# Graph kernel: the last stage's edge groups in consecutive rounds, and the inverse counts spread by TensorE in the middle stage

### Which function is being tuned?

```python
def sage_conv(x, src, dst, num_nodes, W_l, b_l, W_r):
    msg = x[src]
    agg = jax.ops.segment_sum(msg, dst, num_segments=num_nodes)
    cnt = jax.ops.segment_sum(jnp.ones((src.shape[0],), x.dtype), dst, num_segments=num_nodes)
    mean = agg / jnp.maximum(cnt, 1.0)[:, None]
    out = mean @ W_l.T + b_l + x @ W_r.T
    norm = jnp.linalg.norm(out, axis=-1, keepdims=True)
    return out / jnp.maximum(norm, EPS)
...
    # _L0_gnn_ref: h = [x, segment_sum(edge_attr, dst), u]; two layers with relu and layer norm; a third linear layer
    # _L1_gnn_ref: h = relu(sage_conv(x, ...)); h = relu(sage_conv(h, ...))
    x = _layernorm(x + _L0_gnn_ref(x, edge_attr_128, ..., edge_index, batch0), axis=-1)
    x = _layernorm(x + _L1_gnn_ref(x, edge_index, ...), axis=-1)
    return x
```

### Which lines change?

The last stage's schedule is now 47 node groups, the tail, and 25 edge groups in consecutive rounds. Slots of two-deep rings are chosen by the ordinal of the edge group (`turn`), and r2 has three slots. The inverse counts are split once, in the first stage, into three bf16 parts that are kept in SBUF (`inv3`); in the middle stage a matmul with a selecting matrix (`pick3`) spreads a group's counts over 128 partitions of the PSUM bank that the group uses later. The last stage still loads them from DRAM.

```diff
--- before.py
+++ after.py
@@ build
-    LEAD = (rest - 1) // 3
-    late = ["node"] * (rest - 1 - 3 * LEAD) + ["tail"]
-    late += ["none"] * (2 * EG - len(late))
-    phase3 = Schedule(["node"] * (3 * LEAD) + [k for d in range(EG) for k in (late[2 * d], late[2 * d + 1], "edge")])
+    phase3 = Schedule(["node"] * (rest - 1) + ["tail"] + ["edge"] * EG)
...
+        inv3 = sb("inv3", [96, G], BF16)
+        pick3 = sb("pick3", [96, 32], BF16)
...
+        inv_parts = wide[:, 20 * G:21 * G + G // 2].bitcast(BF16).rearrange("p (a n) -> p a n", a=3)
+        inv_left = wide[:, 22 * G:23 * G]
...
-        r2 = sb("r2", [P, 2, G])
+        r2 = sb("r2", [P, 3, G])
@@ setup on GpSimd
+                nc.gpsimd.memset(inv3[:, :], 0.0).then_inc(pick_ready, 1)
+                nc.gpsimd.memset(pick3[:, :], 0.0).then_inc(pick_ready, 1)
+                for part in range(3):
+                    pool.wait_ge(pick_ready, 2 + part)
+                    nc.gpsimd.affine_select(out=pick3[:, :], in_=pick3[:, :], compare_op=ALU.not_equal, fill=1.0,
+                                            base=32 * part, pattern=[[1, 32]], channel_multiplier=-1).then_inc(pick_ready, 1)
@@ first stage, sync engine, round 9
-                        sp.wait_ge(counts_inverted, 1)
+                        sp.wait_ge(parts_ready, 1)
                         sp.dma_start(inv_line, span_g[0:EG, :]).then_inc(counts_moved, 16)
+                        sp.wait_ge(pick_ready, 5)
+                        for part in range(3):
+                            sp.dma_start(inv3[32 * part:32 * part + EG, :], inv_parts[0:EG, part]).then_inc(counts_moved, 16)
@@ first stage, vector engine
-                        V.reciprocal(span_g, span_g).then_inc(counts_inverted, 1)
+                        link(V.reciprocal(span_g, span_g))
+                        by_place = span_g[0:EG].rearrange("p (i j) -> p j i", j=J)
+                        part = [inv_parts[0:EG, k].rearrange("p (j i) -> p j i", j=J) for k in range(3)]
+                        left = inv_left[0:EG].rearrange("p (j i) -> p j i", j=J)
+                        link(V.tensor_copy(part[0], by_place))
+                        link(V.tensor_tensor(left, by_place, part[0], ALU.subtract))
+                        link(V.tensor_copy(part[1], left))
+                        link(V.tensor_tensor(left, left, part[1], ALU.subtract))
+                        V.tensor_copy(part[2], left).then_inc(parts_ready, 1)
@@ sage_phase (in all places (n % 6) // 3 becomes turn(n))
+            def turn(n):
+                return (up(n, "edge") - 1) % 2
+            def r2_slot(n):
+                return n % 3 if res_e else turn(n)
...
-                                e = (n % 6) // 3
-                                at.wait(sp, mean_done, lambda i: up(i, "edge") - 2)
-                                sp.dma_start(inv_count[:, e, :], inv_line.rearrange("(g a) n -> g a n", a=1)[g].to_broadcast([P, G])
-                                             ).then_inc(counts_in[e], 16)
+                                e = turn(n)
+                                if res_e:
+                                    at.wait(sp, mean_done, lambda i: up(i, "edge") - 2)
+                                    sp.dma_start(inv_count[:, e, :], inv_line.rearrange("(g a) n -> g a n", a=1)[g].to_broadcast([P, G])
+                                                 ).then_inc(counts_in[e], 16)
@@ sage_phase, tensor engine, after the transposes of the messages
+                            if not res_e:
+                                at.wait(pe, u_done, lambda i: up(i - 5))
+                                g = at.value(lambda i: up(i + 1, "edge") - 1)
+                                pe.matmul(bank[2 + n % 6][:, :], pick3[:, bass.ds(g, 1)].to_broadcast([96, P]), inv3[:, :],
+                                          start=True, stop=True).then_inc(counts_spread, 1)
...
-                                    mm = pe.matmul(zb[:, j * F:(j + 1) * F], r2[:, (n % 6) // 3, j * F:(j + 1) * F], wl_e,
+                                    mm = pe.matmul(zb[:, j * F:(j + 1) * F], r2[:, r2_slot(n), j * F:(j + 1) * F], wl_e,
@@ sage_phase, vector engine
-                                                 0.0 if at.i < 2 else aggT[:, 1 - e, G - 1:G], ALU.mult, ALU.add).then_inc(sums_done, 1)
+                                                 0.0 if up(at.i + 1, "edge") == 1 else aggT[:, 1 - e, G - 1:G], ALU.mult, ALU.add).then_inc(sums_done, 1)
...
-                            at.wait(dve, z_ready, lambda i: up(i - 5))
+                            at.wait(dve, z_ready, (lambda i: up(i - 2)) if res_e else (lambda i: up(i - 5)))
                             at.wait(dve, sums_done, lambda i: up(i + 1, "edge"))
-                            at.wait(dve, counts_in[e], lambda i: 16 * ((up(i + 1, "edge") + 1) // 2))
-                            V.tensor_tensor(r2[:, e, :].rearrange("p (j i) -> p j i", j=J),
+                            if res_e:
+                                at.wait(dve, counts_in[e], lambda i: 16 * ((up(i + 1, "edge") + 1) // 2))
+                                inverse = inv_count[:, e, :].rearrange("p (i j) -> p j i", j=J)
+                            else:
+                                at.wait(dve, counts_spread, lambda i: up(i + 1, "edge"))
+                                inverse = bank[2 + (at.i + 1) % 6][:, :].rearrange("p (j i) -> p j i", j=J)
+                            V.tensor_tensor(r2[:, r2_slot(at.i + 1), :].rearrange("p (j i) -> p j i", j=J),
                                             aggT[:, e, :].rearrange("p (i j) -> p j i", j=J),
-                                            inv_count[:, e, :].rearrange("p (i j) -> p j i", j=J), ALU.mult).then_inc(mean_done, 1)
+                                            inverse, ALU.mult).then_inc(mean_done, 1)
```

More of the change, by code:

```diff
@@ L275, in build @@
         groups_in = sem("groups_in")
+        pick_ready, parts_ready = sem("pick_ready"), sem("parts_ready")
         same_ready, same_lined = sem("same_ready"), sem("same_lined")
@@ L470, in build @@
         link_s = sem("link_s")
-        counts_moved, counts_inverted = sem("counts_moved"), sem("counts_inverted")
+        counts_moved = sem("counts_moved")
         RANKED = 3 * EG - 1 + 5
@@ L545, in _ @@
                 run_phase(sp, S, DEPTH1 + 2, body)
-                sp.wait_ge(counts_moved, 16)
+                sp.wait_ge(counts_moved, 16 * 4)
                 for s in range(3):
@@ L888, in sage_phase @@
             u_done, raw_ready, sum_done, normed = sem(f"{name}_u"), sem(f"{name}_raw_stats"), sem(f"{name}_sum"), sem(f"{name}_normed")
-            idx_copied = sem(f"{name}_idx_copied")
+            idx_copied, counts_spread = sem(f"{name}_idx_copied"), sem(f"{name}_counts_spread")
             stored = [sem(f"{name}_stored{s}") for s in range(3)]
@@ L954, in body @@
                             g = at.value(lambda i: up(i - STORE, "edge") - 1)
-                            sp.dma_start(edge_rows(h1_table, g), z2[:, (n % 6) // 3].rearrange("p j f -> p (j f)")).then_inc(stored[n % 3], 16)
+                            sp.dma_start(edge_rows(h1_table, g), z2[:, turn(n)].rearrange("p j f -> p (j f)")).then_inc(stored[n % 3], 16)
                     run_phase(sp, S, STORE, body)
@@ L1066, in body @@
                             z = bank[2 + n % 6][:, :].rearrange("p (j f) -> p j f", j=J)
-                            u = z if full else z2[:, (n % 6) // 3]
+                            u = z if full else z2[:, turn(n)]
                             if not full:
@@ L1089, in body @@
                         if S.kind(at.i + 1) == "edge":
-                            e = ((at.i + 1) % 6) // 3
+                            e = turn(at.i + 1)
                             at.wait(dve, msg_turned, lambda i: up(i + 1, "edge"))
@@ L1109, in indices @@
                     def indices(at, ahead):
-                        e = ((at.i + ahead) % 6) // 3
+                        e = turn(at.i + ahead)
                         g = at.value(lambda i: up(i + ahead, "edge") - 1)
```

### What did one profiled run look like?

The page is one execution under the profiler, slowest core; times in us unless marked ns, Lnnn a source line. Parts: engine busy times, 40 slices in busy tenths (PEclk is TensorE's granted clock), DMA queues, the critical chain, the costliest instruction groups (busy, mean ns, idle before and its releaser), DMA issues. The chain is left out here.

```text
span 1514.7 us, 37179 instructions
## 1 busy us (share of the span) xinstructions
PE 1230.6 (81%) x9235; PEld 1107.8 (73%) x9260; DVE 1036.9 (68%) x3100; ACT 1091.4 (72%) x4266; POOL 834.4 (55%) x842
## 2 busy tenths in 40 slices
PE   1799999999999999999996789989587776454552
PEld 0699999999999999999995667777455554344441
DVE  3688888888888898778785477777355563444442
ACT  0367777777777789999998599999699993333332
POOL 2277777777777665565564655543377703333333
PEclk9999999999999999999999799999799997878786
DMA  4344434444344333434433799998699962323230
GB/s 112 103 131 133 136 135 135 135 138 131 126 138 138 118 127 126 146 127 143 136 118 114 227 290 295 289 289 288 205 291 297 296 206 77 102 88 101 93 98 28
DMA packets 142051, 242.61 MB, mean 160 GB/s; under 512 B 29766, under 2 KB 31816, under 8 KB 141846
## 3 DMA queue, kind: packets, MB, share of 16 engines
q1 hardware_dynamic: 129173, 216.85, 43.4%
q0 software_dynamic: 12800, 24.85, 6.4%
HBM read 146.47 MB, written 96.54 MB: 160 GB/s over the span
## 5 line engine op out<-in xcount | busy, mean ns | idle before, releaser
L857 POOL TENSOR_TENSOR x<-v,ln_raw 128x512 f32<-128x512 f32 x123 | 128.9, 1048 | 201.3 <-DVE inv L766 199.9
L1035 ACT ACTIVATE junk<-bank 128x128 f32<-128x128 f32 x592 | 179.9, 443 | 69.7 <-PE bank L1004 69.7
L1145 POOL DMA_INDIRECT out_dram<-results,out_idx x100 | 98.5, 985 | 196.8 <-ACT results L1045 121.9
L1001 PE MATMUL bank<-wbuf,x1T 128*128 128x128 f32 x1184 | 202.6, 297 | 0.0
L999 PE MATMUL bank<-bias_rows,ones 96*128 96x512 bf16 x148 | 61.5, 416 | 164.8 <-ACT results L1045 115.0
L1001 PEld LDWEIGHTS bank<-wbuf,x1T 128*128 128x128 f32 x1184 | 190.3, 213 | 6.5 <-issue 0.3
L733 DVE BATCH_NORM_STATS2 ln_raw<-results 128x6 f32<-128x256 f32 x492 | 182.4, 418 | 3.7 <-ACT results L687 3.7
L1045 ACT ACTIVATE x<-bank,nmean,inv 128x128 f32<-128x128 f32 x392 | 173.8, 734 | 2.5 <-DVE nmean L1083 2.5
L865 POOL TENSOR_TENSOR xb<-xg,bias 128x512 f32<-128x512 f32 x123 | 159.5, 1297 | 7.9 <-PE bank L602 7.9
L1035 ACT ACTIVATION_READ_ACCUMULATOR junk<-bank 128x1 f32 x592 | 158.3, 374 | 0.0
L782 DVE SCALAR_TENSOR_TENSOR v<-bank,inv,xb 128x128 f32<-128x128 f32 x492 | 137.9, 343 | 28.3 <-PE bank L609 27.8
(11 more groups left out here) (162 smaller groups left out, 3491.2 us busy)
## 6 DMA issues: line engine op xcount, KB each, us to landing
x_table<-x SPq DMA_DIRECT2D x122, 256.0 KB, 2.1
h_table<-results SPq DMA_DIRECT2D x122, 256.0 KB, 2.1
rows<-h_table SPq DMA_DIRECT2D x122, 256.0 KB
xg<-x_table SPq DMA_DIRECT2D x122, 256.0 KB, 3.4
xg<-in_x_dram SPq DMA_DIRECT2D x97, 256.0 KB, 2.7
out_dram<-x SPq DMA_DIRECT2D x97, 256.0 KB, 3.9
inv_count<-inv_line SPq DMA_DIRECT2D x50, 256.0 KB, 4.1
rows<-x_table SPq DMA_DIRECT2D x25, 256.0 KB
```

What stands on the lines that cost most here:

```text
L857: Q.tensor_tensor(x1[:, n % 3], v3[:, n % 2], on_rows(ln_part(1 - at.i % 2, 1)[:, 2]), ALU.subtract).then_inc(x1_centred, 1)
L1001: mm = pe.matmul(zb[:, j * F:(j + 1) * F], x1T[:, n % 2, j * F:(j + 1) * F], wr_e if edge else wr1, start=False, stop=j == J - 1 and not edge)
L1035: nc.scalar.activation(junk[:, j, :], bank[2 + n % 6][:, j * F:(j + 1) * F], ACT.Square, accum_out=ssq[:, n % 2, j:j + 1]).then_inc(ssq_re ...
```

### How fast was the old version?

| what | value |
| --- | --- |
| median time | 1513.22 us |
| the profiled execution | 1516.82 us, its span 1514.7 us |
| busy over the span | PE 1230.6 (81%), DVE 1036.9 (68%), ACT 1091.4 (72%), POOL 834.4 (55%) |
| 900 to 1000 us (middle stage) | PE 89.74, DVE 74.19, ACT 93.73 us busy; DMA share 0.93; granted TensorE clock 1.00 |
| 1120 to 1200 us (node rounds of the last stage) | 25 copies to x1T; PE 64.15, DVE 42.67, ACT 80.00 us busy; DMA share 0.92; clock 1.00 |
| 1300 to 1350 us (edge groups of the last stage) | PE 26.99, DVE 20.60, ACT 18.75, POOL 18.69 us busy; DMA share 0.31; clock 0.76 |

### What was predicted before the run?

GpSimd's scatters were taken to bound the last stage at 5.2 us a round: first scatter at 1263 us, plus 130, plus 10, a span of 1403; with -3, +2 and -1.5 us for other terms, 1401 us, range 1382 to 1432.

### What happened to the run time?

New time over old: 0.9274, so faster.

The kernel takes 1403.56 us (median of four runs, 1402.26 to 1405.14), against 1513.15 us before: a ratio of 0.9274, 95% interval 0.9258 to 0.9290. The profiled execution took 1402.26 us with a span of 1400.4 us.

A forecast was written before the change was run, and what follows sets the result against it.

The forecast's parts named there:

- The stage was bound by latency: Last stage before the change: no engine full, PE busy 26.99 of 50 us, edge groups 10.6 us apart.
- The round: 5.2 us, GpSimd's four scatters setting the pace: Last stage, consecutive edge groups: four scatters starting 1.3 us apart make GpSimd set a round of 5.2 us.
- TensorE's clock: Last stage: PE's work per edge group, 5.7 us at a granted clock of 0.76, about 4.3 at full clock.
- The scatters end last: End of the last stage: first scatter at 1263 us, then 130 us, then 10; the other chain gives 1389.
- The middle stage: -3 us for 25 vanished loads: Middle stage: 25 loads of 256 KB vanish, against a matmul and a PE wait per edge group: -3 us.
- The first stage: +2 us for the vector copies that split the counts: First stage: the added vector copies cost +2 us.
- From span to time: -1.5 us: Whole kernel: the time is put 1.5 us below the span.
- The way to the other side: Last stage's edge groups stay 10.6 us apart, new PE wait costs 1 us in 25 groups: 1543 us; slower given 0.03.

### Why was the prediction right in its sum, and where three steps missed?

The forecast was 1401 us and the kernel took 1403.56 us. **The cause is the schedule of the last stage.** With the schedule alone, and the inverse counts loaded from DRAM as before, the kernel took 1400.83 us; with the spread by TensorE alone and the old schedule it took 1518.81 us, 1.0021 (1.0012 to 1.0031) of before. Consecutive rounds brought the edge groups from 10.6 us apart to 3.92, and the kernel then ended with GpSimd's scatters.

*The stage was bound by latency*, the engines waiting for each other and none of them full. This held. Before, edge groups came 10.6 us apart with PE busy 27 of 50 us. In consecutive rounds they come (1324.57 - 1230.44) / 24 = 3.92 us apart, with PE busy 30.00 of 30 us and DVE 28.75. What the latency consisted of was settled in part. Edge groups in every third round use only two of the six PSUM banks, so TensorE waited for the normalisation of the group two before, 80.9 us in 16 groups. With the old schedule, but all six banks in turn and ScalarE and VectorE unrolled for it, that wait disappeared, and the interval fell only to 9.2 us: TensorE then waited 3.2 us for each group's own operand, held up by a chain of residual sum, bn_stats, scan, mean product, square root and copy. The Trainium skill, "Perfetto Trace Analysis", section "Matmul Optimizations", asks to make use of all 8 PSUM banks; the run with six in place of two agrees that more banks help, its span being 31.9 us below that with the spread and the old schedule, and shows that this would not have been enough.

*The round: 5.2 us, GpSimd's four scatters setting the pace.* This step missed. Each edge group's result has a place of its own in `results`, so nothing in the rounds waits for a scatter; GpSimd doesn't slow the engines, it falls behind them. The rounds took 3.92 us, and the last edge group's copy to x1T came at 1324.57 us, not at 1356. The work per group had been put at 4.3 us for PE and 4.4 for DVE, from busy shares of before; measured, PE has at most 3.92 us, DVE 28.75 / 30 x 3.92 = 3.8 us. Part of DVE's difference are the two empty rounds before, each with its own reciprocal of 0.2 us, which the estimate counted in.

*TensorE's clock.* The estimate took PE's work from a granted clock of 0.76 to full clock, and so it came: 1.00, the level of 2.4 GHz, in the new edge stage, where PE has no gaps. The 0.76 of before was a mean of both levels: in steps of 2 us PE did nothing from 1310 to 1312 us, the clock was 0.50, the level of 1.2 GHz, from 1314 to 1316 while PE was busy throughout, and 1.00 from 1316 to 1318. The Trainium skill, "TensorE: Matmul & The Clock Gate", section "What's actually happening", says that the throttled state is the default and that activity releases it; the trace agrees, with 0.76 at 27 of 50 us busy and 1.00 at 30.00 of 30. What the clock alone is worth here wasn't tried.

*The scatters end last.* This step made the sum, and it held. It put the first scatter at 1263 us, then 130 us for 100 scatters, then 10 us to the end. Measured: the first began at 1260.32 us, the last 128.25 us later at 1388.57, and the span ended 11.8 us after that, at 1400.4. The other engines had finished at 1342.5 us. That the first term came so near was luck in part. The first scatter waits for the last stores of node rows, and the prediction put it five and a half rounds of 5.2 us and a landing behind the first edge group's copy. Measured, the last of these stores was issued at 1254.64 us (timeline of SyncE in the kernel after), 24.2 us or 6.2 rounds of 3.92 us behind that copy, and the scatter began 5.7 us later: the rounds were taken too long, and their number and the landing too small.

```profile
1254.64 0.37 SPq L975 DMA_DIRECT2D out_dram<-x  x1
```

That the scatters' number sets the end, and not the rounds, was shown by taking half of them away: the span fell by 44.0 us to 1356.4, although the rounds ended 3.4 us later. Behind the first scatter the error in the round lay off the path that ends last. Ahead of it the round counts: 6.2 rounds of 5.2 us would have begun the scatters 8 us later, by an estimate from these numbers. The Trainium skill, "Perfetto Trace Analysis", section "What "DMA-bound" means", lists an issuing engine's track that is solid with slices as a limit of its own, besides the DMA engines; the trace agrees: from 1350 to 1375 us POOL is busy 19.22 us with 0.30 us between two scatters, and the DMA share is 0.14.

*The middle stage: -3 us for 25 vanished loads.* This missed. The stage, from its first copy to x1T to that of the last stage, lasted 243.7 us in the two traces with the loads (before, and the schedule alone) and 242.7, 243.2, 243.7 and 244.9 us in the four with the spread: no gain outside the scatter of the traces. The DMA share did fall, from 0.93 to 0.82 between 900 and 1000 us, but hardly anything had been waiting for those loads. In the kernel before, the product waited for them twice in the whole stage, from 840 to 1080 us, 0.7 us in all, and once from 900 to 1000 us (engine and line, what it waited for: us, times, longest):

```profile
DVE r L1100 <- DMA inv_count<-inv_line: 0.3, 1, 0.3
```

ACT was busy 93.73 of these 100 us before and is busy 93.26 after. A busy share of the DMA engines was taken for a bound.

*The first stage: +2 us for the vector copies that split the counts.* This was about right in size. The middle stage's first copy came at 838.0 and 836.8 us in the two traces without the spread and at 839.5 to 840.9 us in the four with it, 3 us later on average. The five added operations take DVE 3.3 us, from the end of the reciprocal to the end of the last cast (timeline of DVE in the kernel after):

```profile
49.18 3.35 DVE L764 RECIPROCAL results<-results 128x512 f32<-128x512 f32 x1
52.57 0.62 DVE L768 CAST results<-results 25x512 bf16<-25x512 f32 x1
...
55.47 0.41 DVE L772 CAST results<-results 25x512 bf16<-25x512 f32 x1
```

That fits the 3 us, but no run separates these operations from the three loads and the setup on GpSimd that came with them. It is a cost that the spread doesn't earn back: the schedule without it ran in 1400.83 us.

*From span to time: -1.5 us.* This missed. The forecast span, with the terms of the two other stages, was 1402 us, and the measured one 1400.4. The prediction then took off 1.5 us, the median before (1513.22 us) against the span of the profiled execution (1514.7 us), which are two different executions. That profiled execution itself took 1516.82 us, 2.1 more than its span; after the change the profiled execution took 1.9 us more than its span, and the median lies 3.2 above that span. So this term had the wrong sign and was 4.7 us off, and the span, put 1.6 us too high, took a part of that back.

*The way to the other side*, the scan chain keeping consecutive groups 10.6 us apart and a new PE wait costing 1 us in each of 25 groups of the middle stage, did not come. The groups come every 3.92 us, the scan taking 1.27 us of it; that the other links of the chain now overlap with those of other groups is how the waits read, and no run tried them one by one. The middle stage did not grow.

### What carries over to other kernels?

Where a pipeline leaves rounds empty and no engine is full, look at what each round waits for; filling the rounds turned 10.6 us per group into 3.9, while six banks in place of two, in loops unrolled for it, gave 1.4 us. Then work out the end by two chains, that of the rounds and that of the engine that empties the pipeline. An engine for which nothing waits until the end doesn't set the rounds' pace but adds its backlog behind them, here 46 us from the last normalisation to the last scatter's issue. Before a DMA share is taken for a bound, look at who waits: here the share was 0.93, and the product waited 0.3 us in 100 for the loads that were then taken away.

### What did the hardware show?

The pace at which GpSimd issues scatters hardly depended on how busy the DMA engines were: 1.30 us each on average at a DMA share of 0.83 (1270 to 1300 us) and 1.29 at 0.14 (1350 to 1375 us). The span ended 11.8 us after the last of them was begun, as it did before the change (1502.89 to 1514.7 us), and 7.7 us after it with half as many scatters; what sets that remainder wasn't tried.
